# How GpSimd paces the gathers of a graph aggregation: a full wait twice in 24 gathers, or a partial wait in every 8

### Which function is being tuned?

```python
xn = _layernorm(x, axis=-1)                      # x: 6250 nodes x 256, float32
# _L0_gnn_ref(xn, W_self, W_neigh, b, src, dst), 100000 edges, sorted by dst:
msg = xn[src]
agg = jax.ops.segment_sum(msg, dst, num_segments=n)
deg = jax.ops.segment_sum(ones, dst, num_segments=n)
out = relu(xn @ W_self + (agg / maximum(deg, 1)[:, None]) @ W_neigh + b)
# then x = x + out + mix(xn), and x = x + gat_gated_experts(_layernorm(x))
```

### Which lines change?

GpSimd's loop takes one half at a time. The first seven gathers of a half count on the semaphore of their place in the ring, the eighth on a new one, `s_last`. After its eighth gather GpSimd waits for the seven others of the half. After the fourth gather of the next half it waits for the eighth and signals the half as landed. The look-up in `freed` and the wait for room for the half after stand in the middle of a half too, where before the look-ups stood ahead of the waits for landing. The semaphore `s_room`, which nobody waited for, is gone.

```diff
-                for h in range(0, HALVES, 3):
-                    ahead = [freed(x) if x in range(QUART, HALVES) else None for x in (h, h + 1)]
-                    if h:
-                        rows(h - 1, SHALF)
-                        rows(h - 2, SHALF)
-                        pool.sem_inc(s_landed, 2)
-                    if ahead[0] is not None:
-                        room(h, ahead[0])
-                    gathers(h, 0, SHALF)
-                    if h + 1 < HALVES:
-                        if ahead[1] is not None:
-                            room(h + 1, ahead[1])
-                        gathers(h + 1, 0, SHALF // 2)
-                        last = freed(h + 2) if h + 2 in range(QUART, HALVES) else None
-                        rows(h + 1, SHALF // 2)
-                    rows(h, SHALF)
-                    pool.sem_inc(s_landed, 1)
-                    if h + 1 < HALVES:
-                        gathers(h + 1, SHALF // 2, SHALF)
-                    if h + 2 < HALVES:
-                        if last is not None:
-                            room(h + 2, last)
-                        gathers(h + 2, 0, SHALF)
...
+                def gather(h, u):
+                    at = h * SHALF + u
+                    pool.indirect_dma_start(msg[:, h % QUART, u, 0:D], None, c.xn_tab,
+                                            bass.IndirectOffsetOnAxis(ap=t.idx[:, at:at + 1], axis=0)).then_inc(
+                                                s_g[h % QUART] if u < SHALF - 1 else s_last, 16)
...
+                def landed(h):
+                    pool.wait_ge(s_last, 16 * (h + 1))
+                    pool.sem_inc(s_landed, 1)
+
+                for h in range(HALVES):
+                    for u in range(SHALF // 2):
+                        gather(h, u)
                     if h:
+                        if h + 1 in range(QUART, HALVES):
+                            pool.wait_ge(s_mm, freed(h + 1))
+                        landed(h - 1)
+                    for u in range(SHALF // 2, SHALF):
+                        gather(h, u)
+                    pool.wait_ge(s_g[h % QUART], 16 * (SHALF - 1) * (h // QUART + 1))
+                landed(HALVES - 1)
```

More of the change, by code:

```diff
@@ L707, in aggregate @@
         bank = [ps(f"ag_ps{i}", [P, 512]) for i in range(BANKS)]
-        s_hot, s_mm, s_acc, s_init, s_landed, s_room = (c.sem("ag_" + n) for n in ("hot", "mm", "acc", "init", "landed", "room"))
+        s_hot, s_mm, s_acc, s_init, s_landed, s_last = (c.sem("ag_" + n) for n in ("hot", "mm", "acc", "init", "landed", "last"))
         ring = msg[:].rearrange("p q u r -> p (q u r)")
@@ L851, in freed @@
                     return pool.value_load(t.freed[:, at:at + 1], min_val=2 * JB + 1, max_val=2 * JB + ROUNDS)
[L853 to L858, removed]
-                for h in range(0, HALVES, 3):
-                    ahead = [freed(x) if x in range(QUART, HALVES) else None for x in (h, h + 1)]
-                    if h:
-                        rows(h - 1, SHALF)
-                        rows(h - 2, SHALF)
-                        pool.sem_inc(s_landed, 2)
-                    if ahead[0] is not None:
-                        room(h, ahead[0])
-                    gathers(h, 0, SHALF)
-                    if h + 1 < HALVES:
-                        if ahead[1] is not None:
-                            room(h + 1, ahead[1])
-                        gathers(h + 1, 0, SHALF // 2)
-                        last = freed(h + 2) if h + 2 in range(QUART, HALVES) else None
-                        rows(h + 1, SHALF // 2)
-                    rows(h, SHALF)
-                    pool.sem_inc(s_landed, 1)
-                    if h + 1 < HALVES:
-                        gathers(h + 1, SHALF // 2, SHALF)
-                    if h + 2 < HALVES:
-                        if last is not None:
-                            room(h + 2, last)
-                        gathers(h + 2, 0, SHALF)
-                    elif h + 1 < HALVES:
-                        rows(h + 1, SHALF)
-                        pool.sem_inc(s_landed, 1)
+                def landed(h):
[4 more added lines that the diff above has]
+                        gather(h, u)
+                    if h:
+                        if h + 1 in range(QUART, HALVES):
[5 more added lines that the diff above has]
+                landed(HALVES - 1)
             @block.vector
```

### What did one profiled run look like?

How to read it: one execution, slowest core, us unless ns; L and a number is a source line. 1 busy time by engine, 2 the same in 40 slices (tenths; PEclk the granted TensorE clock), 3 DMA queues, 4 the chain that set the end, 5 groups by cost and what they waited for, 6 DMA issues and landing times. The chain is left out here.

```text
span 2428.9 us, 26364 instructions
## 1 busy us (share of the span) xinstructions
PE 1835.6 (76%) x7528; PEld 1303.4 (54%) x7528; DVE 1197.5 (49%) x2204; ACT 888.9 (37%) x1904; POOL 1494.1 (62%) x1512
## 2 busy tenths in 40 slices
PE   4688889978667786776444779999999999961335
PEld 3555555555445454554333756766776776741323
DVE  6444333346455464554234953433635454544488
ACT  2533445454353353444421522232323223221134
POOL 2366666666666666666664057777777777777530
PEclk8889989988788788887767579999999999985555
DMA  5444333244434434435422971231222214135554
GB/s 183 160 131 147 87 89 89 85 121 150 118 114 136 123 115 138 135 106 164 136 86 71 295 264 41 55 94 41 78 56 56 78 41 95 41 89 145 166 186 152
DMA packets 197047, 282.84 MB, mean 116 GB/s; under 512 B 43024, under 2 KB 147443, under 8 KB 195762
## 3 DMA queue, kind: packets, MB, share of 16 engines
q0 software_dynamic: 61280, 115.13, 18.5%
q1 hardware_dynamic: 97218, 121.11, 15.2%
q10 hardware_dynamic: 38416, 44.96, 5.7%
HBM read 195.29 MB, written 85.80 MB: 116 GB/s over the span
## 5 line engine op out<-in xcount | busy, mean ns | idle before, releaser
L846 POOL DMA_INDIRECT ag_msg<-xn_tab,step_src x784 | 790.3, 1008 | 421.4 <-issue 220.5
L1851 POOL DMA_INDIRECT edge_rows<-hx_d,gat_src x648 | 628.2, 969 | 209.6 <-issue 200.5
L1151 PE MATMUL ag_ps<-ag_msg,ag_hot 128*128 x1760 | 508.3, 442 | 288.5 <-POOLq L865 205.3
L1151 PEld LDWEIGHTS ag_ps<-ag_msg,ag_hot 128*128 128x128 f32 x1760 | 378.6, 222 | 408.9 <-issue 346.8
L905 DVE TENSOR_TENSOR acc<-acc,ag_ps 128x257 f32 x440 | 186.1, 423 | 612.6 <-PE ag_ps L1151 578.4
L1330 ACT ACTIVATE gat_self<-iota_row,step_nloc 128x128 f32<-128x128 f32 x880 | 269.1, 388 | 302.2 <-PE ag_ps L1151 157.0
L2026 PE MATMUL ex_psF<-co_rows 128*128 128x448 f32 x896 | 348.4, 547 | 32.1 <-ACT co_rows L2091 19.7
L2041 PE MATMUL ex_psY<-co_rows 128*128 128x256 f32 x1568 | 344.2, 380 | 0.0
L2041 PEld LDWEIGHTS ex_psY<-co_rows 128*128 128x128 f32 x1568 | 296.5, 190 | 42.8 <-issue 3.7
L1965 DVE TENSOR_TENSOR hi_one_low<-hi_numbers,hi_low 128x2048 bf16<-128x2048 f32 x64 | 146.3, 2286 | 282.4 <-PE hi_ps L2049 282.3
L2026 PEld LDWEIGHTS ex_psF<-co_rows 128*128 128x128 f32 x896 | 170.2, 192 | 193.1 <-issue 151.8
(11 more groups left out here) (384 smaller groups left out, 1952.1 us busy)
## 6 DMA issues: line engine op xcount, KB each, us to landing
y_d<-co_rows ACTq DMA_DIRECT2D x28, 896.0 KB, 4.2
co_rows<-y_d SPq DMA_DIRECT2D x28, 896.0 KB, 10.3
ag_msg<-xn_tab,step_src POOLq DMA_INDIRECT x784, 2.8
xnT<-base_d SPq DMA_DIRECT2D x7, 1792.0 KB, 10.4
edge_rows<-hx_d,gat_src POOLq DMA_INDIRECT x648
base_d<-xnT ACTq DMA_DIRECT2D x7, 1024.0 KB, 6.4
sums_d<-edge_rows SPq DMA_DIRECT2D x5, 1344.0 KB, 4.8
xg<-in_x_dram SPq DMA_DIRECT2D x7, 896.0 KB, 6.1
```

Source lines behind the costliest of these rows:

```text
L846: pool.indirect_dma_start(msg[:, h % QUART, u, 0:D], None, c.xn_tab, bass.IndirectOffsetOnAxis(ap=t.idx[:, at:at + 1], axis=0)).then_inc(s ...
L1151: last = nc.tensor.matmul(bank[(at + r) % BANKS][:, 0:ROWW], hot[:, k, u0 + r * JOIN + j, :], ring[:, j * ROWW:SLOTS * ROWW][:, ds(places[ ...
L1851: pool.indirect_dma_start(G[:, j % RING, w, :], None, c.hx_d, bass.IndirectOffsetOnAxis(ap=plan.idx[:, at + w:at + w + 1], axis=0)).then_i ...
```

### What were the times without the change?

| what | value |
|---|---|
| time, median of 3 runs | 2438.18 us (2434.7 to 2444.07) |
| profiled execution, its own time | 2430.75 us |
| span of the profile | 2428.9 us |
| granted TensorE clock, mean | 0.846 of full speed |
| busy over the span: PE, PEld | 1835.6 us (76%), 1303.4 us (54%) |
| busy over the span: DVE, ACT, POOL | 1197.5 us (49%), 888.9 us (37%), 1494.1 us (62%) |
| from 100 to 1325 us, the stage of the change: PE, DVE, ACT, POOL busy | 895.55, 544.57, 510.42, 790.45 us |
| the same stage: share of the DMA engines, granted clock | 0.40, 0.84 |

### What happened to the run time?

Change in run time: -3.6%.

The changed kernel takes 2346.15 us, median of 8 runs (2343.6 to 2350.81); the kernel before, beside it, 2435.16 us (2426.48 to 2444.07). The ratio is 0.9635, with a 95% interval from 0.9618 to 0.9653: faster by 89 us, or 3.65%. The forecast was 2415 us, with a range from 2396 to 2455: the direction was right, the size was a quarter of the real one.

A forecast was written before the change was run, and what follows sets the result against it. GpSimd's gathers were taken to set the pace: waits of 180 us before and 152 after save some 28 us, less 5 us charged for register loads, net about 23 us, giving 2415 us, range 2396 to 2455.

The forecast's parts named there:

- What bounds the stage: GpSimd sets the pace where the change acts: 784 gathers at about 1.25 us each, 101.7 to 1311.9 us; TensorE waits.
- Waiting for room in the ring: On GpSimd, waiting for room costs almost nothing, 1.8 us, against 199.1 us in 64 waits for its own gathers.
- Fewer full waits against more partial ones: In GpSimd's loop, 64 full waits (180 us) give way to 98 shorter ones (152 us), some 28 us less.
- The lead of one gather: Each new GpSimd wait is for a gather issued one place earlier, which has had 1.25 us more.
- The length of a new wait: On GpSimd, a typical new wait is 2.39 - 1.25 = 1.14 us; 1.55 us with late landings.
- Late landings: They bring GpSimd's old waits from 2.39 to a mean of 2.81 us; the same 0.4 is taken for each new one.
- The register load of the freed count: About 94 GpSimd loads lose their cover, mostly hidden: 5 us charged; strongest contrary case 103 us, kernel about 2513 us.

### Why the direction was right and the size was not

- **What bounds the stage.** The forecast said that GpSimd's gathers set the pace from 101.7 to 1311.9 us and that a microsecond saved there is one saved at the end. Right: the last gather starts 89.4 us sooner, the time is 89 us shorter, and TensorE's idle time ahead of the aggregation's matmuls falls from 288.5 to 201.4 us. Waiting for room in the ring stayed at nothing (0.6 us of waits for TensorE in the changed kernel). The granted clock of the stage rose from 0.84 (100 to 1325 us) to 0.88 (100 to 1235 us in the changed kernel), but TensorE's busy time in it is the same (895.6 and 892.5 us), so the gain does not come from the clock.
- **Fewer full waits against more partial ones.** The forecast put 98 waits, each shorter by one gather's period, in place of 64 full ones. Right, and nearly in size: with the partial waits kept and an increment put behind each, so that the restart stayed at 0.77 us, the waits took 151 us against 182 before, where the forecast had 152 and 180, and the kernel took 2397.5 us, 35 us less than the kernel before. The lead of one gather is what pays: with the eighth gather put back on the semaphore of the others, and nothing else undone, the kernel took 2454.7 us, 108 us more than the changed one and 22 us more than the kernel before.
- **The length of a new wait: the step that failed.** The forecast took the old typical wait beyond the gap (2.39 us) for landing time, subtracted the gather's period of 1.25 us and had 1.14 us left. The wait measures 0.50 us (an idle time of 0.80 to 0.82 less 0.30). The missing 0.64 us is the restart, the time from the last landing to the next start, which the forecast took for landing time. The old wait was followed by increments of a semaphore ahead of the gather, and from last landing to next start took 0.80 to 0.90 us. In the changed kernel the gather itself carries the wait and starts 0.26 us after the landing. The forecast had 152 us for all the new waits; measured are 95 to 99, and 0.54 us of restart in each of 97 is 52 us of that gap of some 55.
- **The main cause, split.** Two things make the 89 us: the gather carries the wait that ends last, and each wait is for a gather issued one place earlier. The first by itself, with the full waits of the old loop kept and only moved so that the gather carries the one that ends last, gave 2397.8 us, 33 to 38 us less than before. The second by itself, with an increment behind each wait, gave 2397.5 us, 35 us less. The two together give more than their sum, because there are 32 more waits on which the short restart saves its 0.54 us, some 17 us. The same increment ahead of the wait gave 2342.9 us: nothing lost. The forecast held the second and had nothing for the first.
- **Late landings.** The forecast carried over 0.4 us a wait for them. The changed kernel's waits have a mean idle time of 1.28 us against a median of 0.82, so 0.46: right.
- **The register load of the freed count.** The forecast held that these 94 loads used to run under the waits for landing and would now stand between gathers; it charged 5 us and feared 103. The trace has it the other way round. Before, none of the 94 ran in the idle time of a wait. In the changed kernel 84 do: the load starts 0.04 us after the landing, although four gathers stand ahead of it in the program, and is under way when the first of these starts. So GpSimd's sequencer runs ahead of its gathers, as the forecast supposed, and the loads cost nothing that can be seen: the gap behind them, in the middle of a half, has a median of 0.30 us. A load on GpSimd takes 0.29 us (median) in the trace, one on VectorE 0.595 us. The Trainium skill (DMA: Bandwidth & Descriptors, section Latency and other measured facts) gives such a load a floor of about 600 ns; on VectorE the trace agrees, on GpSimd the measured time is half of that.
- **The landing itself.** A gather lands 2.8 us after its start (median of all gathers), in all of these kernels. The Trainium skill (DMA: Bandwidth & Descriptors, section Anatomy of one DMA — SWDGE (gpsimd) path) puts most of a transfer's fixed cost, some 2 us, on the receipt of the write and not on the set-up. The trace does not agree. In the kernel with all eight gathers on one semaphore, where nothing of the ring is in flight after a wait, the first packet of the next gather starts 1.65 us after the gather, and the last packet of an awaited gather ends 2.45 us after its start, 0.35 us before the landing. By these records the longest part of the 2.8 us lies ahead of the first packet; whether a packet's record includes the receipt of its write, the trace does not say. None of this covers the half microsecond between landing and the next gather, and that was the larger error.

### What carries over to other kernels?

A wait measured in a profile is landing plus restart, and only the first shrinks with a lead; look at what stands between the wait and the instruction that it releases before scaling it. Where GpSimd issues gathers and sets the pace, let the gather carry the wait that ends last: do increments and look-ups ahead of the wait or behind the gather, and of two waits in a row put the one that ends last first (in this program the later of the two goes to an instruction of its own). Then give the youngest transfer a semaphore of its own and wait for those older than it: one gather's period (1.25 us) comes off every wait.

### What did the runs show of the hardware that was not expected?

- The restart of a gather on GpSimd has two lengths. It is 0.26 us after the last landing when the gather carries that wait (97 waits in each of three kernels: the changed one, the one with an increment ahead of the wait, the one with all eight gathers on one semaphore; and 65 waits in the kernel before with its waits moved and swapped). It is 0.74 to 0.90 us when an instruction ahead of the gather carries the wait: 0.74 for a lone wait, 0.77 to 0.80 for one increment that carries it, 0.90 with a second increment.
- The extra half microsecond passes before the sequencer is done with the gather. What stands behind the gather is executed 0.03 us after the landing when the gather carries the wait, and 0.53 us after it when a lone instruction does; the engine starts the gather some 0.22 us later in both. That the sequencer prepares a gather while the gather waits, and can do so only then, would fit, but was only argued.
- An increment between two gathers that wait for nothing is free (gap 0.30 us, as without it), and so is a register load with the wait that uses it. An increment between a wait and a gather costs 0.5 us.
